# Turning the normalised tiles of two feed-forward stages by transposing DMAs instead of TensorE products

## What was changed

In both feed-forward stages the units T (and DT in `FRONT`) are no longer done by TensorE, VectorE and ScalarE. The sync program issues a transposing DMA from the normalised tile `xn` to `xnT`, both in SBUF, once the tile is there and the chunk that held this buffer has been used. Issues stand in turns with the stores of the chunk before; the loads of a chunk's inputs stand behind them. The windowed attention keeps its own turns on TensorE. DU1 stands two steps later in `FRONT`.

```diff
-         16: [("DN", 3)], 17: [("DT", 3)], 18: [("DU1", 0)], 19: [("DU1", 1)]}
+         16: [("DN", 3)], 17: [("DT", 3)], 20: [("DU1", 0)], 21: [("DU1", 1)]}
...
+            def turn(k, c, t):
+                gc = (k * 2 + 1) * NC + c
+                L = gc * 4 + t
+                e.wait_ge(sem["xn"], L + 1)
+                if c >= 2:
+                    e.wait_ge(sem["u1_ps"], 2 * (k * NC + c - 1))
+                elif k:
+                    e.wait_ge(sem["vw_ps"], 8 * (NC - 1 + c))
+                else:
+                    e.wait_ge(sem["kr_ps"], NC)
+                e.dma_start_transpose(out=xnT[gc % 2][:].rearrange("p (k j) -> p k j", k=8)[:, :, t * 128:t * 128 + 128],
+                                      in_=xn[L % 4][:]).then_inc(sem["xnT_m"], 16)
...
             def ffn_moves(k, src, xin, xout):
                 if k:
                     ffn_loads(k, 1, src, xin)
-                for c in range(NC):
-                    use = k * NC + c
-                    if c + 2 < NC:
+                else:
+                    for t in range(4):
+                        turn(k, 0, t)
+                ffn_loads(k, 2, src, xin)
+                for c in range(NC + 1):
+                    for t in range(4):
+                        if c:
+                            store_x2(k, c - 1, t, xout)
+                        if c + 1 < NC:
+                            turn(k, c + 1, t)
+                    if 1 <= c < NC - 2:
                         ffn_loads(k, c + 2, src, xin)
...
@@ windowed attention, sync program @@
                 if n >= 1:
                     store_pair(n - 1)
+                if n - NPC + 8 in (3, 4, 5, 6):
+                    turn(1, 0, n - NPC + 5)
...
@@ TensorE @@
             def wait_turned(gc):
-                e.wait_ge(sem["xnT_a"], 2 * (gc - NC + 1))
-                e.wait_ge(sem["xnT_d"], 2 * (gc - NC + 1))
+                if gc // NC == 2:
+                    e.wait_ge(sem["xnT_a"], 2 * (gc - 2 * NC + 1))
+                    e.wait_ge(sem["xnT_d"], 2 * (gc - 2 * NC + 1))
+                else:
+                    e.wait_ge(sem["xnT_m"], 64 * (gc - NC + 1 if gc < 2 * NC else gc - 2 * NC + 1))
...
-                elif kind == "T":
-                    transposes(b, gc * 4 + i)
...
@@ ScalarE, and VectorE likewise for even tiles @@
-                if kind == "T" and i % 2 == 1:
-                    if c >= 2:
-                        e.wait_ge(sem["u1_ps"], 2 * (use - 1))
-                    turned(b, gc * 4 + i)
...
@@ VectorE, normalise: when one of the four xn buffers is free @@
-                if L >= 4:
-                    e.wait_ge(sem["t_ps"], L - 3)
+                M = L - 4
+                if 0 <= M < nt:
+                    e.wait_ge(sem["t_ps"], M + 1)
+                elif 2 * nt <= M < 3 * nt:
+                    e.wait_ge(sem["t_ps"], M - nt + 1)
+                elif M >= nt:
+                    e.wait_ge(sem["xnT_m"], 16 * (M - nt + 1 if M < 2 * nt else M - 2 * nt + 1))
```

More of the change, by code:

```diff
@@ L350, in build @@
         sems("first_ld", "const_ld", "tab_one", "ones_set", "vst_set", "w_ffn", "w_wo", "w_kw", "w_vw", "w_qw", "w_ow")
-        sems("ln_st", "ln_mv", "ln_ve", "ln_rstd", "xn", "t_ps", "xnT_a", "xnT_d")
+        sems("ln_st", "ln_mv", "ln_ve", "ln_rstd", "xn", "t_ps", "xnT_a", "xnT_d", "xnT_m")
         sems(*["xa_ld%d" % i for i in range(8)], "xnT0", "w_lat", "w_up")
@@ L490, in load_x2, with store_x2 @@
                 e.dma_start(out=xc[i % 2][:], in_=x2v[i]).then_inc(sem["xc_ld%d" % (i % 2)], 16)
+            def turn(k, c, t):
[10 more added lines that the diff above has]
+                                      in_=xn[L % 4][:]).then_inc(sem["xnT_m"], 16)
+            def store_x2(k, c, t, xout):
+                e.wait_ge(sem["x2_sb"], (k * NC + c) * 8 + t * 2 + 2)
+                e.dma_start(out=xout[c * 4 + t], in_=xr[xset(k, c) * 4 + t][:]
+                            ).then_inc(sem["xr_st%d" % xset(k, c)], 16)
+                if k == 0 and c == NC - 2 and t < 2:
+                    load_x2(2 + t)
             def ffn_moves(k, src, xin, xout):
@@ L494, in ffn_moves @@
                     ffn_loads(k, 1, src, xin)
-                for c in range(NC):
-                    use = k * NC + c
-                    if c + 2 < NC:
+                else:
[9 more added lines that the diff above has]
+                    if 1 <= c < NC - 2:
                         ffn_loads(k, c + 2, src, xin)
-                    if k == 0 and c >= NC - 2:
+                    if k == 0 and NC - 2 <= c < NC:
                         for i in range(2):
                             load_x2((c - NC + 2) * 4 + i)
[L502 to L507, removed]
             for n in range(NPC):
@@ L590, in transposes @@
                 else:
-                    drained[b] = ("xnT_a" if L % 2 else "xnT_d", (L - nt) // 2 + 1)
+                    drained[b] = ("xnT_a" if L % 2 else "xnT_d", (L - 2 * nt) // 2 + 1)
             def wait_turned(gc):
-                e.wait_ge(sem["xnT_a"], 2 * (gc - NC + 1))
-                e.wait_ge(sem["xnT_d"], 2 * (gc - NC + 1))
+                if gc // NC == 2:
[3 more added lines that the diff above has]
+                    e.wait_ge(sem["xnT_m"], 64 * (gc - NC + 1 if gc < 2 * NC else gc - 2 * NC + 1))
             e.wait_ge(sem["first_ld"], 16 * len(firsts))
@@ L799, in ffn_pe @@
                     ffn_unit(k, wo, kind, c, i, 5 + side % 3)
-                    side += kind not in ("V1", "U2", "N", "CM", "CN")
+                    side += kind not in ("V1", "U2", "N", "T", "CM", "CN")
             e.wait_ge(sem["acc_sb"], NPC)
@@ L820, in aside @@
                     ffn_unit(1, W["ow"], kind[1:], c, i, b)
-                    return side + (kind != "DN")
+                    return side + (kind not in ("DN", "DT"))
                 if kind == "T":
@@ L952, in turned @@
             def turned(b, L):
-                e.wait_ge(sem["t_ps"], L + 1)
+                e.wait_ge(sem["t_ps"], L - nt + 1)
                 t = L % 4
@@ L1011, in ffn_unit @@
                 gc = (k * 2 + 1) * NC + c
-                if kind == "T" and i % 2 == 1:
-                    if c >= 2:
-                        e.wait_ge(sem["u1_ps"], 2 * (use - 1))
-                    turned(b, gc * 4 + i)
-                elif kind == "CT" and i % 2 == 1:
+                if kind == "CT" and i % 2 == 1:
                     e.wait_ge(sem["u1_ps"], 2 * (NC - 1))
@@ L1256, in ffn_unit @@
                     normalise(gc * 4 + i, xr[xset(k, c) * 4 + i])
[L1257 to L1260, removed]
                 elif kind == "CM":
```

## The computation

```python
x = x + attn_a(layernorm(x))        # causal, 16 heads, low-rank q/k/v
x = x + ffn(layernorm(x))           # feed-forward stage 0
x = x + attn_b(layernorm(x))        # causal with a window of 256
x = x + ffn(layernorm(x))           # feed-forward stage 1, same weights

def ffn(x):                          # x is [4096, 1024] on each core
    P = x @ U1                       # [4096, 256]
    H = gelu(P @ V1 + b1)            # [4096, 4096]
    return (H @ U2) @ V2 + b2
```

## The kernel as it stood

| | us |
|---|---|
| median of 3 runs | 3073.63 (3062.66 to 3239.3) |
| profiled execution, its own time | 3073.67 |
| its span (slowest core) | 3072.1 (all cores 3042.8 to 3072.1) |
| PE busy | 2763.3 (90%) |
| ACT busy | 2028.1 (66%) |
| DVE busy | 1774.8 (58%) |
| POOL busy | 747.3 (24%) |
| PE's share of the chain that ended last | 70% |

### Its profile

One profiled execution on the slowest core, in us unless ns is written; L12 is line 12 of the kernel. 1 busy time (PEld: TensorE's weight loads), 2 busy tenths in 40 slices (PEclk: granted clock), 3 DMA queues, 4 the chain that ended last, 5 costly groups with the idle time before them and its releaser, 6 DMA issues.

```text
span 3072.1 us, 52067 instructions; the slowest of 8 cores (3042.8 to 3072.1 us)
## 1 busy us (share of the span) xinstructions
PE 2763.3 (90%) x14470; PEld 1225.5 (40%) x14752; DVE 1774.8 (58%) x3649; ACT 2028.1 (66%) x2564; POOL 747.3 (24%) x1039
## 2 busy tenths in 40 slices
PE   5988898889888988887999998999999997699999
PEld 3433343334333433333444443444444442244444
DVE  5656766666666666654535454666666655353543
ACT  3579999999999999994454453455555553345445
POOL 3311111111111111212313121233333323263431
PEclk8889999999999999998999999999999997799999
DMA  9200000000000000531433350111111103213221
GB/s 222 74 23 6 10 6 10 6 10 6 8 6 10 6 10 6 90 103 45 84 116 99 109 148 24 39 34 32 41 32 34 32 13 78 61 60 114 105 106 76
DMA packets 72911, 160.72 MB, mean 52 GB/s; under 512 B 8640, under 2 KB 42304, under 8 KB 72512
## 3 DMA queue, kind: packets, MB, share of 16 engines
q1 hardware_dynamic: 66880, 137.45, 14.0%
q0 software_dynamic: 5760, 19.93, 4.1%
HBM read 124.97 MB, written 50.33 MB: 57 GB/s over the span
## 4 chain that ended last, share of the span: by engine, by line
PE 70%; ACT 13%; DVE 7%; issue 6%; DMA 2%; POOL 1%; ACTq 0%; SPq 0%; DVEq 0%; POOLq 0%
ACT pt L993 11%; PE psum L687 10%; PE psum L724 9%; PE psum L743 7%; PE psum L778 7%; PE psum L768 7%; PE psum L855 4%; PE psum L836 3%; PE psum L845 2%; PE psum L920 2%; PE psum L881 2%; PE psum L877 2%; PE psum L637 2%; PE psum L586 2%; PE psum L757 2%
## 5 line engine op out<-in xcount | busy, mean ns | idle before, releaser
L993 ACT ACTIVATE pt<-psum 128x1024 bf16<-128x1024 f32 (+3 forms) x1152 | 1041.9, 949 | 75.7 <-PE psum L687 61.1
L687 PE MATMUL psum<-QB,KB 128*128 128x512 bf16 (+3 forms) x2259 | 640.3, 363 | 92.3 <-ACT pt L993 78.7
L724 PE MATMUL psum<-pt,VB 128*128 128x512 bf16 (+3 forms) x2256 | 639.1, 363 | 65.9 <-DVE accs L1231 46.0
L1216 DVE TENSOR_SCALAR pt<-pt 128x1024 bf16<-128x1024 bf16 x896 | 421.5, 482 | 357.5 <-ACT pt L993 355.2
L1029 ACT ACTIVATE hid<-psum,b_s 128x512 bf16<-128x512 f32 x512 | 349.4, 688 | 352.1 <-PE psum L768 336.1
L1457 POOL TENSOR_TENSOR atn<-accs,lnd 64x512 bf16<-64x512 f32 x128 | 165.8, 1295 | 1073.2 <-ACT lnd L1006 1048.7
L1341 DVE TENSOR_REDUCE mx<-psum 128x1 f32<-128x384 f32 (+2 forms) x512 | 255.1, 540 | 233.6 <-PE psum L881 214.9
L687 PEld LDWEIGHTS psum<-QB,KB 128*128 128x128 bf16 x2304 | 184.1, 97 | 424.2 <-issue 350.3
L724 PEld LDWEIGHTS psum<-pt,VB 128*128 128x128 bf16 x2304 | 217.0, 98 | 311.8 <-issue 117.6
L1110 ACT ACTIVATE pc<-psum 128x1024 bf16<-128x1024 f32 (+2 forms) x192 | 190.2, 991 | 215.4 <-PE psum L903 215.3
L768 PE MATMUL psum<-pl,W_v 128*128 128x512 bf16 x1003 | 300.4, 380 | 6.3 <-DVE atc L1356 4.3
(11 more groups left out here) (121 smaller groups left out, 3562.7 us busy)
## 6 DMA issues: line engine op xcount, KB each, us to landing
xa<-x SPq DMA_DIRECT2D x32, 512.0 KB, 9.0
att<-aD SPq DMA_DIRECT2D x16, 1024.0 KB, 9.4
xr<-x SPq DMA_DIRECT2D x32, 512.0 KB, 9.6
x2D<-xr SPq DMA_DIRECT2D x32, 512.0 KB, 2.7
xc<-x2D SPq DMA_DIRECT2D x32, 512.0 KB, 4.4
xr<-x2D SPq DMA_DIRECT2D x32, 512.0 KB, 8.2
out<-xr SPq DMA_DIRECT2D x32, 512.0 KB, 2.8
aD<-atn SPq DMA_DIRECT2D x64, 128.0 KB, 1.9
```

Source lines behind the costliest of these rows:

```text
L687: ins = e.matmul(bank((g % 2) * 2 + h, o, 512), KB[s][h][:, u * 128:u * 128 + 128], QB[s][h][:, c * 512 + o:c * 512 + 512], start=True, st ...
L724: ins = e.matmul(bank(4 + h, o, 512), VB[p // 2 % 2][:, vo + h * 64:vo + h * 64 + 128], pt[(g - LAG) % 6][:, h * 512 + o:h * 512 + 512], s ...
L993: e.activation(out=pt[g % 6][:].rearrange("p (h j) -> p h j", h=2)[:, :, o:512], in_=psum[:, (g % 2) * 1024:(g % 2) * 1024 + 1024] .rearra ...
L1216: e.tensor_scalar(out=pg, in0=pg, scalar1=P_HI, scalar2=P_LO, op0=ALU.min, op1=ALU.max).then_inc(sem["pt_rdy"], 1)
```

## A guess before measuring

TensorE was taken to bound both feed-forward stages. From 3073.6 us, 25 us of turns came off and 5 us were added for the two openings (2 and 3): 3054 us, range 3034 to 3170.

## Measured

New time over old: 0.9874, so faster.

| | before | after |
|---|---|---|
| median, us | 3083.99 (10 runs) | 3039.22 (9 runs) |
| ratio to before | | 0.9874 (0.9838 to 0.9909) |
| profiled execution, its own time | 3073.67 | 3038.91 |
| span of the slowest core | 3072.1 | 3037.4 |
| median span of the eight cores | 3056.5 | 3022.8 |

The medians hold some executions in which one half of the chip ran at a lower clock; the ratio leaves them out. The kernel is 1.26% faster; 0.64% was forecast, and 3039.2 us lies inside the range given.

The account below looks back on a forecast made before the run.

Parts of the forecast that it names:

- TensorE's own work bounds the chunks: In both feed-forward stages TensorE sets the time: busy 298.42 of 300 us at full clock.
- 56 turns of 0.45 us: 56 of 64 turned tiles lie in the TensorE-bound stretches; at 0.45 us each, 25 us come off the path.
- the copies taken from VectorE and ScalarE bring nothing: Copies out of PSUM run on engines about half busy; taking them away is worth nothing by itself.
- a transposing DMA of a 256 KB tile takes 4 to 5 us and fits into 6.6 us: Between a chunk's last normalised tile and its first reader, the DMA's 4 to 5 us fits, so TensorE doesn't wait.
- The rival, 10 us a tile: TensorE waits some 13 us in each of 14 chunks: about 3230 us; slower by over 2% got 0.28.
- the sum for the first opening: From last normalised tile to its reader takes 2.5 us before the change; a DMA loses some 2 us there.
- The 3 us allowed for the second opening: In the second opening the last turn is issued only some steps before its reader; 3 us loss allowed.

## Looking back

### Why the time fell by twice what was forecast

The steps of the forecast one by one, against this and the other runs:

- That TensorE's own work bounds the chunks, and that 56 turns of 0.45 us, 25 us, come off the path: this held. The chunk period fell from 50.14 to 48.35 us, four times 0.45 us, and the chunks of the two stages got 10.6 and 12.0 us shorter, 22.6 us together. Some 1 us was lost in the last chunk of stage 0, where the first key product waits 1.6 us for a PSUM bank instead of 0.6. With idle transposing products put back on TensorE in the chunks, the DMAs kept and nothing copied, the period was 50.14 us again and the kernel took 3056.22 us, ratio to before 0.9971 (0.9959 to 0.9984).
- That the copies taken from VectorE and ScalarE bring nothing: this held, by the same run.
- That a transposing DMA of a 256 KB tile takes 4 to 5 us and fits into 6.6 us: it took 3.1 us of 6.1 and left about 2.9 us, and TensorE waits for no turned tile in any chunk but those of the openings. The rival, 10 us a tile, didn't come true. Its danger was real: with every tile turned twice in sequence the kernel took 3139.03 us.
- The failed step is the sum for the first opening. The forecast took it as a latency that grows, from 2.5 us between the last normalised tile and its reader, "so a DMA loses some 2 us there". That latency did grow, on core 7 from 2.7 to 3.6 us, by 0.9 us instead of 2. But the opening got 11.3 us shorter, 37.6 to 26.3 us, and for that the sum had no term: the forecast looked at the last tile alone. The trace of before showed more. TensorE waited before each of the four turns for its normalised tile, 13.0 us in all, and behind the first two turns the output products of the third and the fourth tile stood in the same in-order queue. Those products feed the sums and moments of their tiles, so each of these two waits of 3.5 us put off all that was left. The products behind them also ran at a granted clock of 0.68 and 0.60. On core 7 the output products took 28.2 us; with the turns out of the queue they ran in one piece, in 14.5 us at a clock of 1.00. What did it was not the DMA: with TensorE turning the tiles as before, and only the order of the units changed so that all output products come first, the opening took 25.6 us and the kernel 3054.82 us, ratio 0.9973 (0.9961 to 0.9985). And with the DMAs kept and idle products put back at the old places, the opening took 38.3 us with the same 13.0 us of waits.
- The 3 us allowed for the second opening didn't show. The stretch that holds it took 824.4 us before and 824.3 after: TensorE waits 1.7 us for the turned tiles there, and waits there for other engines anyway. The cores differ in this stretch by 7.6 us before and 9.1 after, so a small loss could hide in it. It also holds the later place of the first feed-forward product, which was not tried alone.

So the measured fall is 34 us between the two profiled executions. Its main cause is TensorE's own time in the chunks, 22.6 us, forecast at 25. The other cause is the order of work in TensorE's queue in one opening, 11.3 us, forecast as a loss of 2. The interval of the ratio, 28 to 50 us, holds that. The measured time lies within the range given, 5 us above its lower end, but no step of the forecast leads to the 11.3 us; that the range was wide enough for them was luck.

The Trainium skill, in "TensorE: Matmul & The Clock Gate", Part 4, gives about 275 ns for a 128x128 transpose on TensorE in a kernel's context. The trace of before has 219 ns as the median duration of one, but eight of them hold the engine only 0.45 us, because they overlap; for a bound engine the step between the starts is the price.

### What to carry to other kernels

In a fixed in-order list, price a unit not only by its duration but by what stands behind it while it waits. A wait in front of a unit whose followers don't need it can be taken away by reordering alone. Here this made one opening 12 us shorter, 37.6 to 25.6 us, and needed no DMA. Work moved from a bound engine to a DMA brought here its step time, 0.45 us a tile, and no more. That holds only while the landing plus the issuing queue's delay stays under the spare time before the reader; work out that spare time from the timeline, with the queue's own order in it. Once it is used up, the loss can be larger than the wait. With every tile turned twice, TensorE of core 7 waited 23.4 us for turned tiles in the chunks of stage 1, and that stretch of the core took 33.3 us more (417.2 against 383.9 us), since the granted clock was below full after many of the waits (0.85 in the 7 us around one of 3.18 us).

### What the runs showed of the hardware

A transposing DMA of 128x1024 bf16 within SBUF landed in 3.1 us (median), against 2.7 us for a plain store of 512 KB to DRAM, and its issue held the sync queue for 1.22 us against 0.33. The 64 of them added 67,584 packets, 16.78 MB and about 80 us of the sixteen engines' time (16.8% of 3037.4 less 14.0% of 3072.1 us). By an estimate from these, which takes the other transfers' time as unchanged, that is some 1.25 us for each and about 210 GB/s; the queue's other transfers came to 320 GB/s (137.45 MB in 430 us). The Trainium skill, in "Advanced Engine Details and Errata", X-Bar Transpose (TRN2), has transposing DMAs as fast as regular ones; here they were slower, and the measurement decides.

Beside the loads of the next stage's weights, which GpSimd's queue issues and not the sync queue, a turn can be very late. With each tile turned twice, these were among the DMA issues of core 7 between 1420 and 1500 us:

```profile
W_qw<-qw POOLq DMA_DIRECT2D x4, 512.0 KB, 21.3
...
xnT<-xn SPq DMA_TRANSPOSE x9, 3.1
```

The median turn landed in 3.1 us there too, but one took 26.9 us, and TensorE waited 26.2 us for it; on the eight cores the slowest turn took 26.1 to 28.3 us. In the kernel after, the slowest took 5.4 us. Whether the late one waited for the weights' packets or for something else of that load wasn't tried.
